# Issuing the second pair's key transfers from ScalarE, and the weighted sum ahead of the closing in every step

## The edit

For the second pair (p = 1) SyncE no longer issues the 12 transfers of k. ScalarE issues them instead: those of the high part right behind its own copy of the middle part (steps 14 and 16), the others in steps 15 and 17, as soon as VectorE has the low part. And in TensorE's steps the weighted sum, which stood behind the closing's visit and the turning of the maxima up to step 96, now stands in front of both in every step.

```diff
@@ -377,6 +377,8 @@
                     sp.wait_ge(st_pe, 3 * NU * 2 * (p - 1))
                 if n == 0 and p >= 1:
                     zero_rows(p)
+                if p == 1 and which == 1:
+                    return
                 sp.wait_ge(pj_act, 10 * p + 5 + n)
                 for c, combo in enumerate(COMBOS):
                     if combo[which] == 0:
@@ -711,6 +713,18 @@
                 act.wait_ge(rest_ok, 2 * G * p + n + 1)
                 copy(parts[:, which, g, 1, :], qk[:, g, :]).then_inc(mid_ok, 1)
 
+            def stack_k(n, high):
+
+                g = n % 2
+                if high:
+                    act.wait_ge(pj_act, 10 + 5 + n)
+                else:
+                    act.wait_ge(split_ok, 2 * G + n + 1)
+                for c, combo in enumerate(COMBOS):
+                    if (combo[1] == 0) == high:
+                        act.dma_start(kst[c:KS:len(COMBOS), 1, g * HG:(g + 1) * HG, :], parts[:, 1, g, combo[1], :]
+                                      ).then_inc(stack_in[1], 16)
+
             def exps(b, u, j):
                 n = 3 * (NU * b + u) + j
                 act.wait_ge(st_pe, n + 1)
@@ -768,6 +782,10 @@
                     project(*piece_at(T))
                 if split_at(T, MIDDLES):
                     middle(*split_at(T, MIDDLES))
+                if split_at(T, MIDDLES) in ((1, 2), (1, 3)):
+                    stack_k(split_at(T, MIDDLES)[1], True)
+                if split_at(T, STACKS) in ((1, 2), (1, 3)):
+                    stack_k(split_at(T, STACKS)[1], False)
                 for b, v in visits_at(T, ACT_VISITS):
                     if b < B - 1:
                         visit(b, v)
@@ -1565,15 +1583,13 @@
                     shifted(b, k // 3, k % 3)
                 if piece_at(T):
                     project(*piece_at(T))
-                if sums_at(T) is not None and T > B * BANKS:
+                if sums_at(T) is not None:
                     weigh(*divmod(sums_at(T), NU))
                 for b, v in visits_at(T, PE_VISITS):
                     if b < B - 1:
                         visit(b, v)
                 if turned_at(T) is not None:
                     maxima_turned(turned_at(T), T)
-                if sums_at(T) is not None and T <= B * BANKS:
-                    weigh(*divmod(sums_at(T), NU))
 
             def hidden(e):
                 pe.wait_ge(xdT_ok, e + 1)
```

## The program it belongs to

```python
x = x + retention(layernorm(x))
q = layernorm(x) @ wq + bq          # k, v from ctx
scores = jnp.einsum('bqhd,bkhd->bhqk', q, k)
attn = jax.nn.softmax((scores - causal) / SCALE, axis=-1)      # SCALE = 16
x = x + jnp.einsum('bhqk,bkhd->bqhd', attn, v).reshape(B, S, D) @ wo + bo
x = x + experts(layernorm(x))       # argmax gate, w1, relu, w2
```

## The kernel as it stood

| | |
|---|---|
| time, median of 3 runs | 413.44 us (412.78 to 414.41) |
| profiled execution, own time | 414.74 us |
| its span | 413.0 us |
| TensorE matmul busy | 375.9 us, 91% |
| VectorE busy | 267.1 us, 65% |
| ScalarE busy | 182.6 us, 44% |
| GpSimd busy | 140.9 us, 34% |
| chain that ended last | TensorE 74%, VectorE 12%, issue 4%, SyncE's queue 3%, DMA 3%, ScalarE 2% |

### One profiled run, no edit

How to read it: one execution, slowest core, us unless ns; L and a number is a source line. 1 busy time by engine, 2 the same in 40 slices (tenths; PEclk the granted TensorE clock), 3 DMA queues, 4 the chain that set the end, 5 groups by cost and what they waited for, 6 DMA issues and landing times.

```text
span 413.0 us, 8823 instructions
## 1 busy us (share of the span) xinstructions
PE 375.9 (91%) x3368; PEld 312.4 (76%) x3368; DVE 267.1 (65%) x673; ACT 182.6 (44%) x364; POOL 140.9 (34%) x256
## 2 busy tenths in 40 slices
PE   8889999979599999998798878879999999999993
PEld 8779859746475677666676557869989989989991
DVE  3769955887467878677868536545646746665650
ACT  3221352236365647665645664233425334533430
POOL 4474503224233647335446554501110111011101
PEclk9999999999899999999989999988999999999999
DMA  7994057266410660057001017179988989887000
GB/s 237 297 250 122 0 157 201 77 233 185 125 52 2 167 197 29 27 145 218 29 27 51 31 39 249 45 240 409 332 291 283 312 251 314 285 310 233 26 11 6
DMA packets 61022, 67.10 MB, mean 162 GB/s; under 512 B 13236, under 2 KB 55798, under 8 KB 60980
## 3 DMA queue, kind: packets, MB, share of 16 engines
q1 hardware_dynamic: 58564, 62.36, 48.2%
q0 software_dynamic: 1728, 3.85, 2.7%
q10 hardware_dynamic: 688, 0.33, 0.3%
HBM read 43.04 MB, written 9.51 MB: 127 GB/s over the span
## 4 chain that ended last, share of the span: by engine, by line
PE 74%; DVE 12%; issue 4%; SPq 3%; DMA 3%; ACT 2%; POOL 1%; POOLq 0%; DVEq 0%; ACTq 0%
PE bank L1586 17%; PE bank L1604 7%; PE bank L1310 6%; PE bank L1396 4%; PE bank L1619 3%; PE bank L1608 3%; PE bank L1240 3%; PE bank L1230 3%; DVE mx L957 3%; PE bank L1454 2%; PE bank L1274 2%; PE bank L1375 2%; PE bank L1316 2%; PE bank L1254 2%; PE bank L1334 2%
## 5 line engine op out<-in xcount | busy, mean ns | idle before, releaser
L719 ACT ACTIVATE pT<-bank 128x512 f32<-128x512 f32 x96 | 55.1, 597 | 20.1 <-PE bank L1371 9.8
L545 POOL TENSOR_SCALAR_AFFINE_SELECT pT<-pT 128x256 f32<-128x256 f32 (+1 forms) x96 | 45.9, 487 | 48.0 <-ACT pT L719 47.1
L625 POOL DMA_INDIRECT out_dram<-region_q x20 | 19.4, 970 | 122.1 <-DVE region_q L1133 114.3
L808 ACT ACTIVATE hT_high<-bank 128x384 fp32r<-128x384 f32 (+1 forms) x48 | 21.8, 454 | 75.8 <-PE bank L1586 75.8
L1155 DVE SCALAR_TENSOR_TENSOR hT_low<-bank,hT_high 128x384 fp32r<-128x384 f32 (+1 forms) x48 | 24.6, 513 | 33.6 <-ACT hT_high L808 33.6
L957 DVE TENSOR_REDUCE mx<-bank 128x2 f32<-128x512 f32 x64 | 42.5, 682 | 2.3 <-PE bank L1341 2.1
L1586 PE MATMUL bank<-xdT,region_k 128*128 128x160 f32 x256 | 36.1, 299 | 0.0
L1586 PEld LDWEIGHTS bank<-xdT,region_k 128*128 128x128 f32 x256 | 35.1, 190 | 0.0
L1604 PE MATMUL bank<-w_high,hT_high 128*128 128x256 f32 x128 | 34.1, 293 | 0.0
L1604 PE MATMUL bank<-w_low,hT_high 128*128 128x256 f32 x128 | 32.7, 283 | 0.0
L651 ACT ACTIVATE oT<-bank 128x256 f32<-128x256 f32 (+1 forms) x42 | 17.4, 415 | 28.8 <-PE bank L1396 23.4
(11 more groups left out here) (216 smaller groups left out, 933.6 us busy)
## 6 DMA issues: line engine op xcount, KB each, us to landing
region_k<-in_L_ffn_w_dram SPq DMA_DIRECT2D x14, 1024.0 KB, 7.3
region_w<-in_L_ffn_w_dram SPq DMA_DIRECT2D x7, 1024.0 KB, 6.5
region_v<-in_L_ffn_w_dram SPq DMA_DIRECT2D x7, 1024.0 KB, 6.3
region_q<-parts SPq DMA_DIRECT2D x48, 128.0 KB
region_k<-parts SPq DMA_DIRECT2D x48, 128.0 KB
region_q<-in_L_ffn_w_dram SPq DMA_DIRECT2D x4, 1024.0 KB, 7.9
region_q<-slots SPq DMA_DIRECT2D x21, 130.0 KB, 4.2
slots<-blank SPq DMA_DIRECT2D x1, 2600.0 KB, 13.6
```

Of the source, the lines that this page charges most:

```text
L545: pool.affine_select(out=view, in_=view, compare_op=ALU.is_ge, fill=0.0, base=0, pattern=[[0, heads], [1, P]], channel_multiplier=-1).then ...
L719: act.activation(pT[:, n % 6, :], bank[2 + n % 2], ACT.Exp, scale=1.0 / D ** 0.5).then_inc(exp_ok, 1)
```

## Measured

Run time went up by 1.5%.

The changed kernel takes 417.60 us (median of 6 runs, 415.43 to 419.63) against 413.11 us of before in the same sittings (409.27 to 415.03): the ratio is 1.015, 95% interval 1.0107 to 1.0193. It is slower by about 1.5%. Some executions are in a slower state, at a lower granted clock; every ratio here is of fast runs alone, so it can differ a little from the quotient of the medians beside it, which count all runs.

A forecast was written before the change was run, and what follows sets the result against it. Taken as bounds: the second pair's stacking, for which TensorE waits, then TensorE itself with short waits for VectorE. Transfers 1.3 + clock 0.3 + order 1.1 = 2.7 us, so 413.4 falls to 410.7 us, range 408.4 to 413.6.

The forecast's parts named there:

- 1.3 us for the transfers: Stacking of the second pair: TensorE stands 3.5 us for SyncE's transfers; with k's twelve on ScalarE, 1.3 us of it gained.
- 1.1 us for the order: TensorE's steps: weighted sum in front fills waits, at most 3.2 us; less later closing and negated maxima, 1.1 us gained.
- up to 3.2 us for waits of TensorE that the sum would fill: Weighted sum, 0.79 us, fills TensorE's waits before the closing's second half and the turned maxima: at most four times.
- 1.8 us looked free to fill: TensorE's waits for the turned maxima, 1.8 us in two places, which the 0.79 us weighted sum in front would fill.
- the two times 0.79 us of the forecast: Before the closing's second half TensorE waits 2.3 us in two places; the 0.79 us weighted sum fills each.
- 2.2 of the 3.5 us: ScalarE issues about 7.2 us between steps 14 and 17, its exponentials come late; only 1.3 of 3.5 us is gained.
- The way to slower that the prediction named: ScalarE's issues hold up exponentials, 7.2 us replaces the 3.5 us wait, later turning cancels order's gain: 417.1 us; slower 0.13.
- The clock: Low clock behind TensorE's idle, 0.77 in 110 to 112 us; a shorter idle spares part of it: 0.3 us gained.

## Afterwards

### Why the prediction was wrong

The kernel became slower by 1.5% where 2.7 us of gain were forecast. Both main terms of the sum, 1.3 us for the transfers and 1.1 us for the order, came out as losses: about 0.7% with the transfers changed alone, 1.2% with the order changed alone.

1. *The main cause is the order: turning the row maxima behind the weighted sum holds VectorE.* The prediction counted up to 3.2 us for waits of TensorE that the sum would fill, less 2.1 us because the closing and the negated maxima come later where nothing waited: 1.1 us of gain. With the order changed alone the kernel is slower by a ratio of 1.0117; with it changed only in the steps that turn the maxima, 1.0156; with it changed only in the others, 0.9997. The step that failed is the price of a later turning. The waits for it were read on TensorE alone, where 1.8 us looked free to fill; VectorE's own wait for the same instruction, four times as long, was not read. VectorE runs its program in order, and the negation of the turned maxima stands in it ahead of the closing's records and the next maxima. It stood idle 7.6 us for the turning in before, over seven sequences, and 11.2 us with the sum in front: at four of the seven TensorE had nothing to wait for, and there VectorE stands 0.89 us longer each time. TensorE pays this later, with 2.6 us of waits for the closing's records where it had 0.6, and 1.9 us for the negated maxima's transfer where it had none. Between the same two weighted sums it takes 101.7 us, against 96.8 us with the sum in front in the other steps only. With the closing put back in front and only the turning behind the sum, VectorE still stood 11.1 us and the ratio was 1.0107; that shows the late turning to be enough by itself. Whether the late closing adds to it stays open.

2. *The filled waits were real, and given back.* In the steps without a turning the wait for the first normalised half fell from 2.3 to 0.7 us, nearly the two times 0.79 us of the forecast. But its second half's wait rose from 0.6 to 2.8 us, since its transposes start later by a sum. The prediction named this price, but not that it would take back the whole gain.

3. *The transfers: the limit was read rightly, the price on ScalarE wrongly.* The prediction said that SyncE's issues, 0.60 us each, back to back, set when TensorE can start the second pair, and that ScalarE's part would cost 2.2 of the 3.5 us. With all twelve transfers of k on ScalarE and the old order the kernel is slower, ratio 1.007. ScalarE's issues take 0.62 us each, about as estimated. What was missed is a circle of waits: ScalarE's first three issues delay its own copy for the second half of k; VectorE takes that half's remainder ahead of the first half's low part; and ScalarE waits for this low part (1.42 us) before it can issue three more (1.88 us) and compute the next exponential. TensorE stood 3.9 us for it, as long as it had stood for the transfers, and worked at a granted 0.50, 1.2 GHz, behind it. With only the high part's six transfers on ScalarE, which wait for nothing but ScalarE itself, the kernel is faster: 407.3 us against 412.0, ratio 0.9917.

   On what a second queue can give, the Trainium skill (DMA: Bandwidth & Descriptors, Issuing engines are not separate DMA queues) says that transfers issued by several engines run on the same 16 DMA engines, and that issuing from several saves only the time of issuing, which it calls usually small relative to the transfer. No run here shows on which engines the transfers ran. The time of issuing was not small here: one issue took 0.60 us, and the rate rose from 202 to 249 GB/s in 98 to 102 us once two engines issued.

4. *The way to slower that the prediction named* gave 417.1 us, near the measured 417.6. The nearness is luck: it had the right two reasons but put all of the loss on ScalarE's issues and let the order come out even. The larger part was the order: in the trace of the changed kernel 3.9 of the 5.9 us by which it is late at step 98 arise after step 38, where only the order differs.

5. *The clock* was to gain 0.3 us from a shorter pause. The pause didn't shrink, it moved: TensorE idles 3.9 us, to 102 us, instead of 3.5 us, to 110 us. Nor did the low clock behind it shrink. The changed kernel shows 0.50 from 102 to 106 us and 0.66 in 106 to 108; before had 0.77 in 110 to 112, and then, a row that the prediction didn't read, 0.50:

```profile
112.00:114.00 2.00, 2.00 (x16) 1.57 (x17) 1.24 (x2) 1.23 (x4) 0.79 (x3) 0.50 0.04 8
```

### What to carry to other kernels

Before filler work is put ahead of an instruction that another engine waits for, read that engine's wait for it too: a wait on the filled engine may be the shorter end of a longer wait elsewhere, and a small product that feeds an in-order engine belongs in front. A compute engine can take over transfers where they depend on its own last result and little of its work is due behind them; here the six that did gained 0.8%, the twelve of which half also waited for VectorE lost 0.7%. After a wait has been filled, look one visit further for where it came back.

### What was not expected of the hardware

The granted clock differs between traces ahead of anything that the change touches: from 90 to 92 us it was 1.00 in the trace of before and 0.57 in that of after, and one projection there took 1.96 us in the one and 3.25 us in the other. Whether that is chance stays open. TensorE's instructions up to there are the same in all eight kernels that were profiled, which speaks for chance; but the three with the sum in front in the steps without a turning all have the low clock there (0.57, 0.52 and 0.61) and the other five have 1.00, which speaks against it. The 1.3 us are no small error against a difference of 4.5 us in the medians, so the causes above rest on timed runs, and on stretches in which the clocks agree.

Two queues together brought the DMA share of the stretch from 98 to 102 us from 0.73 to 1.10 without slowing an issue much: 0.61 us on ScalarE and 0.57 to 0.61 us on SyncE (medians of its groups of issues), where SyncE alone had 0.59 to 0.60.
